# One-core attention and expert kernel: landmark means on TensorE, convolution rows from normalised rows through DRAM, and another order of TensorE's work before the inverse

**Trace summary.** One profiled execution on the slowest core, in us unless ns is written; L12 is line 12 of the kernel. 1 busy time (PEld: TensorE's weight loads), 2 busy tenths in 40 slices (PEclk: granted clock), 3 DMA queues, 4 the chain that ended last, 5 costly groups with the idle time before them and its releaser, 6 DMA issues.

```text
span 670.5 us, 13064 instructions
## 1 busy us (share of the span) xinstructions
PE 464.4 (69%) x4416; PEld 388.7 (58%) x4416; DVE 349.1 (52%) x1381; ACT 240.6 (36%) x661; POOL 239.0 (36%) x251
## 2 busy tenths in 40 slices
PE   2599998967766301015797959886988899997700
PEld 2377575457766301013687649874688887897600
DVE  4965613064999702267467176665136670118525
ACT  2425431542000000123373526537255365465501
POOL 2000000057778877405003530067035450067071
PEclk9769999967877755557797969989899799999955
DMA  8680000480000000004243326543138584387211
GB/s 230 182 226 1 1 0 1 182 226 1 5 2 0 0 0 1 0 0 142 77 132 114 116 65 190 148 135 112 56 111 219 144 224 123 104 234 203 72 47 47
DMA packets 76235, 64.95 MB, mean 97 GB/s; under 512 B 10673, under 2 KB 61066, under 8 KB 76178
## 3 DMA queue, kind: packets, MB, share of 16 engines
q1 hardware_dynamic: 52242, 47.64, 24.7%
q0 software_dynamic: 7168, 8.45, 4.9%
q10 hardware_dynamic: 16768, 8.13, 4.3%
HBM read 41.64 MB, written 22.55 MB: 96 GB/s over the span
## 4 chain that ended last, share of the span: by engine, by line
PE 36%; DVE 22%; POOL 19%; issue 11%; ACT 5%; DMA 4%; SPq 1%; POOLq 0%; ACTq 0%; DVEq 0%
POOL gathered L590 16%; PE PS L1765 6%; PE PS L1776 5%; PE PS L1748 5%; PE PS L1737 3%; POOL yg L618 3%; PE PS L1535 2%; DVE sh L1311 2%; PE PS L1487 2%; DVE st L1175 2%; DMA scores<-dstage 2%; DVE newton L1191 1%; DVE root L1193 1%; DVE newton L1192 1%; ACT fin L837 1%
## 5 line engine op out<-in xcount | busy, mean ns | idle before, releaser
L590 POOL DMA_INDIRECT gathered<-scores,idx x96 | 107.2, 1117 | 120.8 <-DMA scores<-dstage 91.8
L827 ACT ACTIVATE gT<-PS,biasT 128x128 f32<-128x128 f32 x368 | 103.8, 368 | 68.8 <-PE PS L1765 68.6
L1765 PE MATMUL PS<-xsT,w1t 128*128 128x128 f32 x736 | 105.3, 289 | 18.4 <-issue 15.5
L606 POOL DMA_INDIRECT sorted<-X,pos_i x64 | 64.3, 1004 | 133.5 <-DVE pos_i L1274 115.2
L1765 PEld LDWEIGHTS PS<-xsT,w1t 128*128 128x128 f32 x736 | 95.8, 203 | 23.5 <-issue 23.3
L618 POOL DMA_INDIRECT yg<-result,pos_i x64 | 61.4, 960 | 116.2 <-DMA result<-yt 59.6
L1776 PE MATMUL PS<-w,gT 128*128 x736 | 99.2, 280 | 0.5 <-ACT gT L827 0.5
L1776 PEld LDWEIGHTS PS<-w,gT 128*128 128x128 f32 x736 | 91.8, 197 | 0.8 <-issue 0.7
L1301 DVE COPY yt<-PS 128x256 f32<-128x256 f32 (+1 forms) x48 | 19.8, 412 | 73.2 <-PE PS L1776 70.7
L1663 PE MATMUL PS<-qkp,oht 128*128 128x32 bf16 x1536 | 40.6, 180 | 19.8 <-DVE oht L1110 19.8
L1663 PEld LDWEIGHTS PS<-qkp,oht 128*128 128x128 bf16 x1536 | 39.9, 99 | 20.5 <-issue 20.5
(11 more groups left out here) (272 smaller groups left out, 721.5 us busy)
## 6 DMA issues: line engine op xcount, KB each, us to landing
w1t<-in_L_ffn_W_dram SPq DMA_DIRECT2D x92, 256.0 KB, 3.2
xs<-sorted SPq DMA_DIRECT2D x44, 128.0 KB, 2.3
result<-yt ACTq DMA_DIRECT2D x44, 128.0 KB
scores<-dstage SPq DMA_DIRECT2D x8, 512.0 KB, 2.6
sorted<-zeros SPq DMA_DIRECT2D x2, 1472.0 KB, 12.9
x<-in_L_attn_dense_dram SPq DMA_DIRECT2D x4, 512.0 KB, 6.9
w<-in_L_ffn_W_dram SPq DMA_DIRECT2D x8, 256.0 KB
out_dram<-fin ACTq DMA_DIRECT2D x8, 256.0 KB, 2.5
```

Of the source, the lines that this page charges most:

```text
L590: pool.indirect_dma_start(gathered[:, j:j + 1], None, table, bass.IndirectOffsetOnAxis(ap=idx[:, j:j + 1], axis=0))\
L606: pool.indirect_dma_start(sorted_dram[p].ap(), bass.IndirectOffsetOnAxis(ap=pos_i[:, k, t:t + 1], axis=0), X[:, t, :], None).then_inc(s[f" ...
L827: i = act.activation(gT[:, n % 3, f, :], PS[:, up_bank("tile", n), f * P:(f + 1) * P], ACT.Gelu, bias=biasT[:, f, n:n + 1])
L1765: m = pe.matmul(PS[:, up_bank("tile", n), f * P:(f + 1) * P], w1t[:, n % WS, f * P:(f + 1) * P], xsT[:, g % 2, n - PAIRS[g][0], :], start= ...
```

**Timings so far.**

| | us |
|---|---|
| median of 3 runs | 672.78 |
| the profiled execution | 672.22 |
| its span | 670.5 |
| TensorE busy (matmul) | 464.4 |
| VectorE busy | 349.1 |
| ScalarE busy | 240.6 |
| GpSimd busy | 239.0 |

**Computes.**

```python
def moore_penrose_pinv(x, iters):                      # iters = 6
    scale = jnp.max(abs_x.sum(-1)) * jnp.max(abs_x.sum(-2))     # over all batches and heads
    z = jnp.swapaxes(x, -1, -2) / scale
    for _ in range(iters):
        xz = x @ z
        z = 0.25 * z @ (13 * I - xz @ (15 * I - xz @ (7 * I - xz)))
    return z

x = _layernorm(dense)
q, k, v = jnp.split(x @ qkv_w, 3, axis=-1)             # 8 heads of 64
q_l = q.reshape(b, h, m, l, dh).mean(axis=3)           # m = 32 landmarks of l = 32 rows
k_l = k.reshape(b, h, m, l, dh).mean(axis=3)
attn1 = softmax(q k_l^T);  attn2 = softmax(q_l k_l^T);  attn3 = softmax(q_l k^T)
out = attn1 @ (moore_penrose_pinv(attn2, 6) @ (attn3 @ v))
res = conv_general_dilated(v, conv_w, ...)             # 33 taps along the rows, one filter a head
out = (out + res) @ out_w + out_b
# scores, edge sums and softmax over rows, gating, layer norm, top-2 of 8 experts, layer norm
```

**Patch.** The landmark means come from TensorE: each normalised tile is the stationary operand against four columns of `blockones` (ones in 32-row blocks), and VectorE copies the 128 columns once. Batch 0's normalised rows are stored to DRAM and the windows are loaded from there, so that they are not normalised again. The statistics of the next batch are issued after a batch's normalisation, in two slots. The last two transpose groups stand behind the landmark scores, the second half of the `Gq` product behind the column sums, and two convolution steps instead of four run ahead of the inverse.

```diff
+    normed_dram = nc.dram_tensor("normed", (N, D), F32)
...
-        CONV, CONV_EARLY = 2 * NWIN, 4
+        CONV, CONV_EARLY = 2 * NWIN, 2
...
@@ SyncE
-            sp.wait_ge(s["win_zeroed"], 2)
-            sp.dma_start(xw[PAD:P, 0, :], dense[0, 0:P - PAD, :]).then_inc(s["win_loaded"], 16)
-            inner = bass.AP(dense.tensor, dense.offset + (WIN - PAD) * D, [[D, P], [WIN * D, NWIN - 2], [1, D]])
...
+            sp.wait_ge(s["Xn_ready"], TB)
+            sp.dma_start(normed_dram.ap().rearrange("(t p) d -> p t d", p=P), X[:, tiles_of(0), :]).then_inc(s["Xn_stored"], 16)
 
             sp.wait_ge(s["taps_padded"], 1)
             sp.dma_start(taps_dram[:, :], taps_pad[:]).then_inc(s["taps_moved"], 16)
             sp.wait_ge(s["taps_moved"], 32)
             sp.dma_start(band[:], bass.AP(taps_dram, 0, [[1, P], [NTAP, H], [1, WIN]]))\
                 .then_inc(s["taps_moved"], 16)
+            sp.wait_ge(s["win_zeroed"], 2)
+            sp.wait_ge(s["Xn_stored"], 16)
+            sp.dma_start(xw[PAD:P, 0, :], normed_dram[0:P - PAD, :]).then_inc(s["win_loaded"], 16)
+            inner = bass.AP(normed_dram, (WIN - PAD) * D, [[D, P], [WIN * D, NWIN - 2], [1, D]])
+            sp.dma_start(xw[:, 1:NWIN - 1, :], inner).then_inc(s["win_loaded"], 16)
...
@@ ScalarE
-            for g in range(2, NT // CH):
+            for g in range(2, NT // CH - 2):
                 xT_copy(g)
                 if g == 3 or g == 5:
-                    std((g + 1) // 2, TB)
+                    std((g + 1) // 2)
...
             act.activation(klT[:], PS[:, 7, :].rearrange("p (c n) -> p c n", c=4), ACT.Copy,
                            scale=1.0 / (N // LM)).then_inc(s["prep_copied"], 1)
-            std(B, NWIN)
+            xT_copy(NT // CH - 2)
+            xT_copy(NT // CH - 1)
             act.wait_ge(s["lscores_read"], 1)
             act.activation(A2e[:], A2[:], ACT.Exp).then_inc(s["A2_exped"], 1)
...
@@ VectorE
-            def landmark_sums(b):
-                dve.wait_ge(s["xT_copied"], 2 * (b + 1))
-                dve.reduce_sum(lmT[:, b * LM:(b + 1) * LM],
-                               xT[:, b * N:(b + 1) * N].rearrange("p (l m) -> p l m", m=N // LM), AX)\
-                    .then_inc(s["lm_summed"], 1)
-
+            batch_stats(0)
             for b in range(B):
                 batch_norm(b)
-                if b:
-                    landmark_sums(b - 1)
-                else:
+                if b == 0:
                     pad_taps()
-            landmark_sums(B - 1)
-
-            dve.wait_ge(s["win_loaded"], 48)
-            layernorm(lambda t: xw[:, t, :], lambda t: xw[:, t, :], NWIN, s["win_ready"])
+                if b + 1 < B:
+                    batch_stats(b + 1)
+            dve.wait_ge(s["lm_in_psum"], 1)
+            dve.tensor_copy(lmT[:], PS[:, 1, 0:B * LM]).then_inc(s["lm_copied"], 1)
...
@@ TensorE
+            def landmark_means(b):
+                pe.wait_ge(s["Xn_ready"], TB * (b + 1))
+                for t in range(b * TB, (b + 1) * TB):
+                    m = pe.matmul(PS[:, 1, t * P // LM:(t + 1) * P // LM], X[:, t, :], blockones[:, 0:P:LM], start=True, stop=True)
+                return m
...
-            for g in range(2, NT // CH):
-                xT_group(g)
-                if g == 5:
-
-                    pe.wait_ge(s["taps_moved"], 48)
-                    pe.wait_ge(s["ident_made"], 4)
-                    for k in range(2):
-                        pe.matmul(PS[:, (2, 7)[k], 0:4 * WIN], flip[:], band[:, 4 * k:4 * k + 4, :], start=True, stop=True)\
-                            .then_inc(s["prep_in_psum"], 1)
+            xT_group(2)
+            xT_group(3)
+            pe.wait_ge(s["prep_copied"], 5)
+            pe.wait_ge(s["ident_made"], 2)
+            landmark_means(0)
+            landmark_means(1)
+            xT_group(4)
+            xT_group(5)
+            landmark_means(2)
+
+            pe.wait_ge(s["taps_moved"], 48)
+            pe.wait_ge(s["ident_made"], 4)
+            for k in range(2):
+                pe.matmul(PS[:, (2, 7)[k], 0:4 * WIN], flip[:], band[:, 4 * k:4 * k + 4, :], start=True, stop=True)\
+                    .then_inc(s["prep_in_psum"], 1)
+            landmark_means(3).then_inc(s["lm_in_psum"], 1)
...
-            pe.wait_ge(s["lm_summed"], B)
+            pe.wait_ge(s["lm_copied"], 1)
...
-            for odd in range(2):
+            xT_group(NT // CH - 2)
+            xT_group(NT // CH - 1)
+
+            def g_step(odd):
                 r = slice(DH * odd, DH * odd + DH)
                 for k, l in enumerate((klT, qlT)):
                     for h in range(odd, H, 2):
                         m = pe.matmul(PS[:, 1, (k * H + h) * LM:(k * H + h + 1) * LM], wT[r, k, h // 2, :],
                                       l[r, h // 2, 0:LM], start=True, stop=True)
                 m.then_inc(s["g_in_psum"], 1)
-                if not odd:
-                    pe.wait_ge(s["g_in_psum"], 1)
-
+
+            g_step(0)
             pe.wait_ge(s["xbd_ready"], G)
             for g in range(G):
                 m = pe.transpose(PS[:, 0, g * P:(g + 1) * P], x_bd[:, g, :], ident[:])
             m.then_inc(s["xbdT_in_psum"], 1)
-            pe.wait_ge(s["ident_made"], 2)
             pe.wait_ge(s["A2_ready"], 1)
             pe.matmul(PS[:, 0, 256:512], blockones[:], A2[:, G:G + H, :].rearrange("p h j -> p (h j)"),
                       start=True, stop=True).then_inc(s["colsum_in_psum"], 1)
+            pe.wait_ge(s["g_in_psum"], 1)
+            g_step(1)
...
             def conv_step(n):
                 w, hh = n // 2, n % 2
                 if n == 0:
-                    pe.wait_ge(s["win_ready"], NWIN)
+                    pe.wait_ge(s["win_loaded"], 48)
```

More of the change, by code:

```diff
@@ L168, in sandwich_kernel @@
         E3, o = at("E3", [P, G, N], F32, o)
+        stats, o2 = at("stats", [P, 2 * TB, 6], F32, o)
+        mv, o2 = at("mv", [P, 2 * TB, 2], F32, o2)
+        rstd, o2 = at("rstd", [P, 2 * TB], F32, o2)
         E3T, o = at("E3T", [P, TB, G * P], F32, o)
@@ L186, in sandwich_kernel @@
         rows_in, o = at("rows_in", [NCOL, P], F32, o)
-        stats, o = at("stats", [P, 12, 6], F32, o)
-        mv, o = at("mv", [P, 12, 2], F32, o)
-        rstd, o = at("rstd", [P, 12], F32, o)
         w2_at = -(-o // 32) * 32
@@ L292, in sandwich_kernel @@
             small_loaded taps_padded ident_made pool_step dve_step
-            Xn_ready win_ready xT_in_psum xT_copied
-            lm_summed lscores_in_psum lscores_read A2_exped A2_ready
+            Xn_ready Xn_stored xT_in_psum xT_copied
+            lm_in_psum lm_copied lscores_in_psum lscores_read A2_exped A2_ready
             xbd_ready xbdT_in_psum colsum_in_psum landstats_ready landstats_max z_ready g_in_psum g_copied
@@ L344, in sandwich_kernel, with slot_of @@
             beside["vo"][stage] = [k for k in range(2 * H) if 10 + k * (STAGES - 10) // (2 * H) == stage]
+        def slot_of(b):
+            return slice((b % 2) * TB, (b % 2 + 1) * TB)
         def tiles_of(b):
@@ L474, in _ @@
             sp.dma_start(rows_in[GATE:GATE + E, :], gate_w).then_inc(s["rows_in_loaded"], 16)
-            sp.wait_ge(s["win_zeroed"], 2)
-            sp.dma_start(xw[PAD:P, 0, :], dense[0, 0:P - PAD, :]).then_inc(s["win_loaded"], 16)
-            inner = bass.AP(dense.tensor, dense.offset + (WIN - PAD) * D, [[D, P], [WIN * D, NWIN - 2], [1, D]])
-            sp.dma_start(xw[:, 1:NWIN - 1, :], inner).then_inc(s["win_loaded"], 16)
-            last = N - ((NWIN - 1) * WIN - PAD)
-            sp.dma_start(xw[0:last, NWIN - 1, :], dense[0, N - last:N, :]).then_inc(s["win_loaded"], 16)
+            sp.wait_ge(s["Xn_ready"], TB)
+            sp.dma_start(normed_dram.ap().rearrange("(t p) d -> p t d", p=P), X[:, tiles_of(0), :]).then_inc(s["Xn_stored"], 16)
             sp.wait_ge(s["taps_padded"], 1)
@@ L487, in _ @@
                 .then_inc(s["taps_moved"], 16)
+            sp.wait_ge(s["win_zeroed"], 2)
[3 more added lines that the diff above has]
+            sp.dma_start(xw[:, 1:NWIN - 1, :], inner).then_inc(s["win_loaded"], 16)
+            last = N - ((NWIN - 1) * WIN - PAD)
+            sp.dma_start(xw[0:last, NWIN - 1, :], normed_dram[N - last:N, :]).then_inc(s["win_loaded"], 16)
             sp.dma_start(wqk_sb[:, 0, 0:QK], wq).then_inc(s["small_loaded"], 16)
@@ L629, in _, with std @@
         def _(act):
-            def std(k, n):
-                act.wait_ge(s["var_ready"], k + 1)
-                act.activation(rstd[:, 0:n], mv[:, 0:n, 1], ACT.Sqrt, bias=eps_sb[:, 0:1]).then_inc(s["std_ready"], 1)
+            def std(b):
+                act.wait_ge(s["var_ready"], b + 1)
+                act.activation(rstd[:, slot_of(b)], mv[:, slot_of(b), 1], ACT.Sqrt, bias=eps_sb[:, 0:1]).then_inc(s["std_ready"], 1)
             act.wait_ge(s["eps_made"], 2)
-            std(0, TB)
+            std(0)
             def xT_copy(g):
@@ L643, in _ @@
             xT_copy(1)
-            std(1, TB)
+            std(1)
```

(28 more changed lines are left out.)

**Effect.** The edit cost 0.88% of the run time.

The changed kernel took 678.98 us (median of 4 executions, 678.41 to 680.57) against 673.21 us (median of 4) for the kernel before: a ratio of 1.0088, 95% interval 1.0066 to 1.0111. It is slower by 0.9%, about 5.8 us. The forecast was 670.8 us, in a range of 668.0 to 673.3.

A forecast was written before the change was run, and what follows sets the result against it. One chain through VectorE, TensorE, scores, softmax and scaling bounds the kernel until the inverse, then TensorE. Weighing no gain at the low clock against 2.6 to 3.5 us at 2.4 GHz gave 672.8 - 2.0 = 670.8 us, range 668.0 to 673.3.

The forecast's parts named there:

- The eight small matmuls and a copy: Before the landmark projections: they replace the fourth landmark sum and its wait (30.8 to 33.8 us), estimated at 2 us.
- The 2.3 us taken off VectorE: Between batch normalisations on VectorE: two landmark sums go, 1.13 + 1.13 = 2.3 us gained.
- That the statistics are not really ahead: In the batch normalisations: each batch's statistics still stand directly before its own normalisation; no size given.
- The clock: Before the projections: extra matmuls fill idle time; at 2.4 GHz the 3.48 us halve, 2.6 to 3.5 us gained in all.
- its rival: On TensorE: small matmuls keep the clock at 1.2 GHz, about 674.9 us; slower by over 0.3% had chance 0.08.
- a sum of 0.3 us without it: At the low clock: the inverse starts only about 1.6 us earlier, minus 1.3 us, called no gain.
- The order at the inverse: Between scores and inverse: late transposes (2.14 us), their copies before the exponential and half a landmark product moved give part back.
- Two more convolution steps inside the inverse: Two of four early steps, 2.2 us before the inverse, move inside it, where two steps cost 1.29 us.
- The trip through DRAM has slack: For the convolution: the extra DRAM trip has slack, since its rows are needed only near 45 us.
- strongest way to slower: Clock stays at 1.2 GHz, added work lies on TensorE's full path: about 674.9 us; slower by over 0.3% had chance 0.08.

**Why the prediction was wrong.**

The forecast was 2.0 us faster; the kernel became 5.8 us slower (673.21 to 678.98 us, ratio 1.0088). The main cause is that the change puts new work on TensorE, ahead of the landmark projections, and other work between the landmark scores and the exponential. It has two parts. The 64 landmark passes, with the order of before, gave 1.0035 (675.8 against 673.4 us), some 2.4 us. The new order, whose last transposes and copies stand between the scores and the exponential, raised that to 1.0088, some 3.6 us more. With the sums back on VectorE and the transposes early, all else of the change kept, the kernel took 673.32 us, which can't be told from before (ratio 1.0006, 0.9984 to 1.0028).

The profiled execution of each kernel, with the ratio of all its executions:

| us | projections start | inverse starts | products behind it | first gather | ratio |
|---|---|---|---|---|---|
| before | 33.8 | 51.4 | 109.0 | 139.9 | 1 |
| after | 39.6 | 58.6 | 118.8 | 149.9 | 1.0088 |
| after, half of the passes | 32.3 | 52.7 | 113.0 | 146.3 | 1.0093 |
| all passes, order of before | 37.3 | 54.5 | 112.1 | 143.3 | 1.0035 |
| half of the passes, order of before | 32.9 | 52.4 | 110.1 | 143.4 | 1.0021 |
| after, sums on VectorE, transposes early | 33.8 | 50.9 | 110.2 | 141.3 | 1.0006 |

**The eight small matmuls and a copy, estimated at 2 us so that the projections would start at 30.6 us, were the step that failed most.** The forecast priced the passes of the last batch and took those of the other three as filling for idle time. A tile makes two passes, and a pass with its four moving columns took 0.207 us, little less than a pass of the projections with 128 (0.236 us). In the profiled execution the 64 passes took 13.0 us, 3.2 us a batch, and 9.8 us of them stood ahead of the last batch's. Before, TensorE had only some 8.5 us of idle time between 16 and 34 us, and that in places given by VectorE. Transposes, filter matmuls and projections all stood behind: the projections started at 39.6 us, 9.0 us later than forecast. With half of the passes left out they started at 32.3 us. Forecast for this move was a gain of 3.2 us; measured, with the order of before, was the loss of 2.4 us: 5.6 us of the 7.8 us by which the forecast was off.

**The 2.3 us taken off VectorE never arrived in the changed kernel.** The forecast moved every normalisation up. But the root of batch 2's variances (the batches are counted from 0) stands on ScalarE behind the copies of batch 1's transposes, and these wait for TensorE. The scaling of batch 2 began at 22.5 us both before and after, and that of batch 3, whose roots stood behind copies and transposes that 32 passes had delayed, at 31.0 us instead of 28.6. VectorE waited 6.0 us in all for the roots of batches 1 to 3 instead of 1.1 us. With half of the passes left out, batch 3's scaling began at 27.55 us in the new order and at 27.34 us in the order of before: 1.0 to 1.2 us gained.

**That the statistics are not really ahead** was right: each batch's root still came just before its scaling.

**The clock.** The forecast said that the extra passes might lift the clock and halve the projections, with the opposite as its rival, and weighed 2.6 to 3.5 us gained in that case against a sum of 0.3 us without it, which gave the 2.0 us. The rival was nearer: in the profiled execution all 64 loads took 333 ns and the projections 3.77 us, as at 1.2 GHz, although the granted clock reads 1.00 in those rows. The page "TensorE: Matmul & The Clock Gate" of the Trainium skill, section "Seeing it yourself", warns that the clock events of a trace can be unreliable; the 333 ns beside 1.00 bear that out. The low level is part of the price: where passes ran at the high level, with the order of before, they took 0.115 us, so 64 of them would take 7.4 us instead of 13.0 (an estimate from that trace). But a high level did not bring the time back. With 128 columns a pass the loads fell to 206 ns and the projections to 2.04 us, and the kernel still took 678.38 us (1.0074, 1.0054 to 1.0094). That run does not price the clock by itself, as its passes took 0.231 us each, 14.5 us in all.

**The order at the inverse** was forecast as a loss, and sized a little too small. At the low clock the forecast turned projections 3.2 us earlier into an inverse only 1.6 us earlier, and took off 1.3 us more inside it: 2.9 us in all. The terms that it wrote down do not give the 1.6: 3.2, plus 2.2 for two convolution steps moved away, less 2.14 for the late transposes, is 3.3, so some 1.7 us stood for the copies and the half product without a number of their own. Measured was a difference of some 3.6 us between the two orders with all passes (1.0088 against 1.0035), and of some 4.8 us with half of them (1.0093 against 1.0021).

The forecast did not name a table load of 1.28 us that ScalarE does behind the copies and before the exponential. From the end of the scores to the inverse it took 13.3 us after (45.3 to 58.6), with two convolution steps in it and 2.43 us of idle TensorE, against 12.1 us before (39.3 to 51.4), with four steps; with the sums on VectorE and the transposes early, and two steps, it took 11.4 us (39.5 to 50.9). The page "ScalarE: Activation LUTs", section "What ACT_TABLE_LOAD costs", of the Trainium skill gives about 1283 ns for the load, and the trace agrees (1.28 us). It adds a drain of about 1380 ns to each switch; here no such wait shows, as the load began 0.03 us behind the copies and the exponential 0.01 us behind the load.

What the late transposes cost alone was not run. The kernel with the other moves of the new order, but without the late transposes and the passes, was at 1.0006, which points to the transposes; that the other moves cost nothing beside the passes too is not shown.

**Two more convolution steps inside the inverse** were priced at 1.3 us. From the start of the inverse to the products behind it took 57.7 us before (51.4 to 109.0) and 60.1 us after (58.6 to 118.8), 2.5 us more. The extra steps are 1.29 us of it; the rest is that the first products and scores in it now ran at the low clock (0.85 + 0.85 + 2.11 us against 0.44 + 0.45 + 1.72 us). The moved steps alone do not make that rest: with the same two steps moved, but the sums on VectorE and the transposes early, the stretch took 59.3 us.

**The trip through DRAM has slack**: right. Alone it gave 673.78 us (ratio 0.9988). The window normalisation that it replaces had been off the path, so its removal brought nothing that could be measured.

**The range.** The forecast's strongest way to slower, small matmuls that keep the low clock while the added work lies on TensorE's full path, was the right mechanism, but was given 674.9 us and a chance of 0.08. Neither the 9.8 us of earlier passes nor the table load stands in it with a number.

What stays open: leaving out half of the passes moved the projections by 7.3 us but the time by nothing that can be measured (1.0093 against 1.0088; with the order of before 1.0021 against 1.0035). So the 5.8 us by which the projections slipped can't be read as the loss. In the profiled executions 5.7 us of the 7.3 were left at the products behind the inverse and 3.6 us at the first gather; in both traces with half of the passes one store of scores took 4.8 to 4.9 us instead of 2.6, for a reason that was not found. The rest lies in what one execution can't show: the stretch behind the first gather, which the change does not touch, took between 526.9 and 532.7 us in the eight traces, and the profiled execution of the changed kernel was the slowest of its four, 10.0 us behind at the first gather where the median is 5.8 us behind.

**What to carry to other kernels.**

Price work that is moved to another engine by the passes and the weight loads that it makes there and not by the columns that it streams, at both clock levels, and add it to that engine's work in order: filling "idle" time delays all that stands behind it. Before counting a gain on one engine, look at what each of its steps waits for on the others, here a square root behind two copies behind a transpose. An instruction that only has slack in its result (the late transposes) may still sit, with its copies, ahead of one on the critical path.

**What the runs showed of the hardware.**

- A float32 pass with 128 x 128 stationary and 4 moving columns took 0.115 us from start to start at the high clock and 0.20 to 0.21 us at the low one. Passes of the projections, with 128 moving columns, took 0.128 and 0.236 us. So 124 columns more or less hardly changed the pace; that the weight load sets it fits, but was not tested by itself.
- The landmark passes with 128 moving columns, read in steps of 32 elements and written over each other's columns, took 0.231 us at the high clock. Whether one of these made them slower than the projections' 0.128 us is open.
- The duration of a weight load told the clock better than the granted clock did: 333 ns for 128 x 128 float32 at the low level, 186 to 206 ns at the high one, while in the kernel after the record read 1.00 through the 333 ns loads.
- The executions of one kernel in the experiments spread over 4 to 8 us (for the trip alone 667.33 to 675.06 us), as much as most of the effects; with 12 executions the interval of a ratio still reached 0.2% to either side.
